# Experts' rows in eight buffers, the order of the loads changed, and the down weights issued on ScalarE's DMA queue

## The diff under test

The rows get eight buffers in place of four, and every engine's loop body holds eight experts in place of four. SyncE issues the gate and up weights of expert e+4 and then the rows of expert e+7, each once its buffer is free. The down weights leave SyncE: ScalarE issues those of expert e+3 at the end of its step, once the down product of expert e-1 is done. Weights and results keep four buffers, indexed by the expert's number modulo four; the other edits only carry the new indexing.

```diff
-    KIND, DEEP = EHID, 4
+    KIND, DEEP, LOOP = EHID, 4, 8
 
     w1 = sb("e_w1", [FIRST, DEEP, 2, KIND])
     w2 = sb("e_w2", [REST, DEEP, 2, KIND])
     wd = sb("e_wd", [ECHUNK, DEEP, ECHUNKS, DIM])
-    xb = sb("e_xb", [HALF, DEEP, 2, XCOLS])
+    xb = sb("e_xb", [HALF, LOOP, 2, XCOLS])
...
-        for e in range(2 * DEEP):
-            step(e, e // DEEP, e % DEEP)
-        with engine.Fori(2, EXPERTS // DEEP - 1) as k:
-            for b in range(DEEP):
-                step(DEEP * k + b, k, b)
-        for e in range(EXPERTS - DEEP, EXPERTS):
-            step(e, e // DEEP, e % DEEP)
+        for e in range(LOOP):
+            step(e, e // LOOP, e % LOOP)
+        with engine.Fori(1, EXPERTS // LOOP - 1) as k:
+            for b in range(LOOP):
+                step(LOOP * k + b, k, b)
+        for e in range(EXPERTS - LOOP, EXPERTS):
+            step(e, e // LOOP, e % LOOP)
...
-        return q + (b + n) // DEEP, (b + n) % DEEP
+        return q + (b + n) // LOOP, (b + n) % LOOP
+
+    def uses(q, b):
+
+        return (LOOP // DEEP) * q + b // DEEP + 1
...
-            dn = Wd.rearrange("e (j p) d -> e p j d", p=ECHUNK)
 
             def load_rows(e, b):
                 sp.dma_start(xb[:, b], rows[bass.ds(e, 1)].rearrange("e p t c -> (e p) t c")).then_inc(x_in[b], 16)
@@ -1283,26 +1286,20 @@
                 sp.dma_start(w1[:, b], up[0:FIRST]).then_inc(w_in[b], 16)
                 sp.dma_start(w2[:, b], up[FIRST:DIM]).then_inc(w_in[b], 16)
 
-            def load_down(e, b):
-                sp.dma_start(wd[:, b], dn[bass.ds(e, 1)].rearrange("e p j d -> (e p) j d")).then_inc(d_in[b], 16)
-
             for e in range(DEEP - 1):
                 load_rows(e, e)
                 load_up(e, e)
-                load_down(e, e)
             load_up(DEEP - 1, DEEP - 1)
+            for e in range(DEEP - 1, LOOP - 1):
+                load_rows(e, e)
 
             def step(e, q, b):
-                near = (b + DEEP - 1) % DEEP
-                if not beyond(e + DEEP - 1):
-                    need(sp, y_sb, e)
-                    load_rows(e + DEEP - 1, near)
                 if not beyond(e + DEEP):
                     sp.wait_ge(low_w[1], e + 1)
-                    load_up(e + DEEP, b)
-                if not beyond(e + DEEP - 1):
-                    need(sp, y_ps, e)
-                    load_down(e + DEEP - 1, near)
+                    load_up(e + DEEP, b % DEEP)
+                if not beyond(e + LOOP - 1):
+                    need(sp, y_sb, e)
+                    load_rows(e + LOOP - 1, (b - 1) % LOOP)
...
-                pe.wait_ge(d_in[b], 16 * (q + 1))
+                pe.wait_ge(d_in[b % DEEP], 16 * uses(q, b))
...
+            dn = Wd.rearrange("e (j p) d -> e p j d", p=ECHUNK)
+
+            def load_down(e, b):
+                nc.scalar.dma_start(wd[:, b], dn[bass.ds(e, 1)].rearrange("e p j d -> (e p) j d")
+                                    ).then_inc(d_in[b], 16)
+
+            for e in range(DEEP - 1):
+                load_down(e, e)
...
+                if not beyond(e + DEEP - 1):
+                    need(act, y_ps, e)
+                    load_down(e + DEEP - 1, (b - 1) % DEEP)
```

More of the change, by code:

```diff
@@ L1234, in experts @@
     d_in = [sem(f"d_in{b}") for b in range(DEEP)]
-    x_in = [sem(f"x_in{b}") for b in range(DEEP)]
+    x_in = [sem(f"x_in{b}") for b in range(LOOP)]
     high_w = [sem(f"high_w{m}") for m in range(2)]
@@ L1348, in down @@
                             pe.wait_ge(gate_sb, 2 * e + j // 2 + 1)
-                        ins = mm(PS[0:HALF, BY, tile * DIM:(tile + 1) * DIM], inter[:, b % 2, j, s], wd[:, b, j, :],
+                        ins = mm(PS[0:HALF, BY, tile * DIM:(tile + 1) * DIM], inter[:, b % 2, j, s], wd[:, b % DEEP, j, :],
                                  start=(j == 0), stop=(j == ECHUNKS - 1))
@@ L1364, in _ @@
             steps(pe, step)
-            down(EXPERTS - 1, EXPERTS // DEEP - 1, DEEP - 1)
+            down(EXPERTS - 1, EXPERTS // LOOP - 1, LOOP - 1)
         @block.scalar
@@ L1372, in high_up @@
             def high_up(q, b, m):
-                p = b % 2
+                p, d = b % 2, b % DEEP
                 if m == 0:
-                    act.wait_ge(w_in[b], 32 * (q + 1))
-                copy(pair(w1h, p, m), pair(w1, b, m), SPLIT)
-                copy(pair(w2hl[0:REST], p, m), pair(w2, b, m), SPLIT).then_inc(high_w[m], 1)
+                    act.wait_ge(w_in[d], 32 * uses(q, b))
+                copy(pair(w1h, p, m), pair(w1, d, m), SPLIT)
+                copy(pair(w2hl[0:REST], p, m), pair(w2, d, m), SPLIT).then_inc(high_w[m], 1)
             def high_rows(e, p):
@@ L1410, in low_up @@
             def low_up(e, b, m):
-                p = b % 2
+                p, d = b % 2, b % DEEP
                 dve.wait_ge(high_w[m], e + 1)
-                V.scalar_tensor_tensor(pair(w1l, p, m), pair(w1, b, m), SPLIT, pair(w1h, p, m), ALU.mult, ALU.subtract)
-                V.scalar_tensor_tensor(pair(w2hl[REST:2 * REST], p, m), pair(w2, b, m), SPLIT,
+                V.scalar_tensor_tensor(pair(w1l, p, m), pair(w1, d, m), SPLIT, pair(w1h, p, m), ALU.mult, ALU.subtract)
+                V.scalar_tensor_tensor(pair(w2hl[REST:2 * REST], p, m), pair(w2, d, m), SPLIT,
                                        pair(w2hl[0:REST], p, m), ALU.mult, ALU.subtract).then_inc(low_w[m], 1)
@@ L1430, in result @@
             def result(e, q, b):
+                d = b % DEEP
                 dve.wait_ge(x_in[b], 16 * (q + 1))
                 dve.wait_ge(y_ps, e + 1)
-                need(dve, added[b % 2], 32 * (2 * q + b // 2 - 1))
+                need(dve, added[b % 2], 32 * (LOOP // 2 * q + b // 2 - 1))
                 token, weight = xb[:, b, :, XCOLS - 1], xb[:, b, :, bass.ds(DIM + e, 1)]
-                V.tensor_scalar(tokn[:, b], token, float(SINK), None, ALU.add)
-                V.scalar_tensor_tensor(yb[:, b], PS[0:HALF, BY, 0:2 * DIM].rearrange("p (t d) -> p t d", t=2),
+                V.tensor_scalar(tokn[:, d], token, float(SINK), None, ALU.add)
+                V.scalar_tensor_tensor(yb[:, d], PS[0:HALF, BY, 0:2 * DIM].rearrange("p (t d) -> p t d", t=2),
                                        1.0 / SPLIT, weight.broadcast_to([HALF, 2, DIM]), ALU.mult, ALU.mult
@@ L1452, in step @@
                 if not at(e, EXPERTS - 1):
-                    low_up(e + 1, (b + 1) % DEEP, 0)
+                    low_up(e + 1, b + 1, 0)
                 if not at(e, 0):
@@ L1458, in _ @@
             gate(EXPERTS - 1, 1, 1)
-            result(EXPERTS - 1, EXPERTS // DEEP - 1, DEEP - 1)
+            result(EXPERTS - 1, EXPERTS // LOOP - 1, LOOP - 1)
         @block.gpsimd
@@ L1466, in add @@
                 pool.sem_inc(carrier, 1)
-                need(pool, added[b % 2], 32 * (2 * q + b // 2))
+                need(pool, added[b % 2], 32 * (LOOP // 2 * q + b // 2))
                 pool.sem_inc(carrier, 1)
@@ L1470, in add @@
                     nc.gpsimd.indirect_dma_start(
-                        (out, out2)[b % 2][0:NTOK], bass.IndirectOffsetOnAxis(tokn[:, b, tile:tile + 1], 0),
-                        yb[:, b, tile, :], None, bounds_check=NTOK - 1, oob_is_err=False, compute_op=ALU.add
+                        (out, out2)[b % 2][0:NTOK], bass.IndirectOffsetOnAxis(tokn[:, b % DEEP, tile:tile + 1], 0),
+                        yb[:, b % DEEP, tile, :], None, bounds_check=NTOK - 1, oob_is_err=False, compute_op=ALU.add
                     ).then_inc(added[b % 2], 16)
@@ L1488, in _ @@
             steps(pool, step)
-            add(EXPERTS - 1, EXPERTS // DEEP - 1, DEEP - 1)
+            add(EXPERTS - 1, EXPERTS // LOOP - 1, LOOP - 1)
             merge()
```

## The program it belongs to

```python
xb = x[token_buf].reshape(E, CAP, H)                 # E = 128, CAP = 192, H = 192
gu = jnp.einsum('ech,ehf->ecf', xb, W_gate_up)       # f = 2 * 464
g, u = jnp.split(gu, 2, axis=-1)
inter = jax.nn.silu(g) * u
yb = jnp.einsum('eci,eih->ech', inter, W_down)
yb = yb * w_buf.reshape(E, CAP, 1)
routed = jnp.zeros((T, H), x.dtype).at[token_buf].add(yb.reshape(E * CAP, H))
```

## Baseline

| what | value |
|---|---|
| time, median of 3 runs | 4412.65 us (4406.9 to 4462.45) |
| profiled execution: its own time, its span | 4466.23 us, 4464.6 us |
| experts' stage, read from the DMA rate in the slices | from about 3230 us to the end |
| TensorE matmul busy over the span | 3860.6 us (86%) |
| VectorE, ScalarE, GpSimd busy over the span | 66%, 43%, 35% |
| rows of one expert (e_xb), KB and median time from issue to landing | 240.8 KB, 11.1 us |
| gate and up weights of one expert (e_w), two transfers | 464.0 KB, 5.6 us; 232.0 KB, 9.3 us |
| down weights of one expert (e_wd) | 348.0 KB |

### Profiler output for the unedited kernel

How to read it: one execution, slowest core, us unless ns; L and a number is a source line. 1 busy time by engine, 2 the same in 40 slices (tenths; PEclk the granted TensorE clock), 3 DMA queues, 4 the chain that set the end, 5 groups by cost and what they waited for, 6 DMA issues and landing times. The chain is left out here.

```text
span 4464.6 us, 87385 instructions
## 1 busy us (share of the span) xinstructions
PE 3860.6 (86%) x28984; PEld 3496.5 (78%) x28984; DVE 2967.8 (66%) x8125; ACT 1939.5 (43%) x5925; POOL 1562.6 (35%) x1432
## 2 busy tenths in 40 slices
PE   3777399999999999999999999999678887877773
PEld 2777378888888888888888888888667777777773
DVE  2665367778778777877877787787545555555552
ACT  1333254444445444444544444454244444444341
POOL 1444513333333333333333333333423333233331
PEclk9888699999999999999999999999889999899997
DMA  7777121000000000000000000000066666666666
GB/s 168 183 184 206 42 86 34 20 16 12 13 12 12 11 10 12 10 11 9 10 10 9 10 9 10 8 9 7 22 152 154 161 155 146 148 151 148 150 149 134
DMA packets 233919, 312.77 MB, mean 70 GB/s; under 512 B 76998, under 2 KB 175595, under 8 KB 229138
## 3 DMA queue, kind: packets, MB, share of 16 engines
q1 hardware_dynamic: 159474, 272.65, 24.2%
q0 software_dynamic: 74384, 39.33, 5.0%
HBM read 231.22 MB, written 186.39 MB: 94 GB/s over the span
## 5 line engine op out<-in xcount | busy, mean ns | idle before, releaser
L703 POOL DMA_INDIRECT xdisp<-xrow,slot x768 | 798.3, 1040 | 1224.6 <-DVE slot L1113 994.7
L923 ACT ACTIVATE probT<-PS 99x396 f32<-99x396 f32 x640 | 320.1, 500 | 715.7 <-PE PS L781 715.7
L951 ACT ACTIVATE prob<-PS,nmax 99x197 f32<-99x197 f32 x1280 | 530.7, 423 | 221.7 <-DVE nmax L1140 219.9
L1140 DVE TENSOR_REDUCE nmax<-PS 99x2 f32<-99x394 f32 x640 | 358.5, 560 | 197.4 <-PE PS L771 188.7
L771 PE MATMUL PS<-kT,qT 128*99 128x198 f32 x2048 | 447.9, 341 | 0.9 <-ACT prob L951 0.9
L731 PE MATMUL PS<-probT,vn 99*32 99x198 f32 x2048 | 439.8, 337 | 3.7 <-ACT probT L923 3.7
L823 PE MATMUL PS<-k_wsd,inter 116*99 116x192 f32 x2048 | 379.6, 329 | 0.6 <-DVE inter L1033 0.6
L771 PEld LDWEIGHTS PS<-kT,qT 128*99 128x99 f32 x2048 | 313.1, 165 | 84.4 <-ACT prob L951 41.9
L781 PEld LDWEIGHTS PS<-k_ident,prob 99*99 99x99 f32 x2560 | 310.0, 166 | 83.4 <-DVE prob L1029 42.0
L1349 PE MATMUL PS<-e_wd,e_inter 116*96 116x192 f32 x2048 | 371.3, 336 | 0.5 <-DVE e_inter L1427 0.5
L1029 DVE TENSOR_TENSOR prob<-prob,invs 99x394 f32<-99x394 f32 x640 | 360.6, 563 | 6.9
(11 more groups left out here) (218 smaller groups left out, 10368.5 us busy)
## 6 DMA issues: line engine op xcount, KB each, us to landing
e_w<-in_L_ffn_W_gate_up SPq DMA_DIRECT2D x128, 464.0 KB, 5.6
e_wd<-in_L_ffn_W_down SPq DMA_DIRECT2D x128, 348.0 KB
ximg<-in_x SPq DMA_DIRECT2D x24, 1568.0 KB
xdisp<-empty SPq DMA_DIRECT2D x8, 3852.0 KB, 40.0
e_xb<-xdisp SPq DMA_DIRECT2D x128, 240.8 KB, 11.1
e_w<-in_L_ffn_W_gate_up SPq DMA_DIRECT2D x128, 232.0 KB, 9.3
xdisp<-xrow,slot POOLq DMA_INDIRECT x768
out<-zeros SPq DMA_DIRECT2D x1, 9456.0 KB, 26.8
```

Source lines behind the costliest of these rows:

```text
L703: nc.gpsimd.indirect_dma_start(xdisp[:, :], bass.IndirectOffsetOnAxis(slot[0:rows, p, tile, k:k + 1], 0), xrow[0:rows, p, tile, :], None, ...
L923: return nc.scalar.activation(dst, src, ACT.Copy)
L951: ins = nc.scalar.activation(prob[:, n % 2, tile, 0:TOKENS], tiles(n % 2, ROWS, PADDED, TOKENS)[:, tile, :], ACT.Exp, bias=nmax[:, n % 2, ...
L1140: V.tensor_reduce(nmax[:, n % 2, :], tiles(n % 2, ROWS, PADDED, TOKENS), AX.X, ALU.max, negate=True).then_inc(max_ready, 1)
```

## Measured

Change in run time: +0.77%.

| | median | runs |
|---|---|---|
| before | 4427.3 us (4406.9 to 4471.34) | 20 |
| after | 4460.3 us (4447.74 to 4478.05) | 20 |
| ratio after / before | 1.0077, 95% interval 1.0057 to 1.0097 | |

The kernel became 0.8% slower; 4185 us had been forecast. The profiled execution of the kernel before was one of its longer ones, with a span of 4464.6 us, and that of the kernel after is typical with 4455.6 us, so the two traces show nearly the same length where the medians are 33 us apart. Some 12 us of that lie ahead of the experts, whose first load is issued at 3228.5 us before and 3216.3 us after.

The account below looks back on a forecast made before the run. The prediction took TensorE, held up by late rows, to bound the experts' stage. Of 2.0 us waiting an expert it took 1.8 as gain: 128 x 1.8 = 230 us, 4412.65 - 230 = about 4185 us, range 4110 to 4310 us.

Parts of the forecast that it names:

- a ring of latency, not of throughput: Experts' stage: TensorE waits 2.0 us an expert for rows, from late issue and landing, not DMA load; eight buffers open it.
- The sum of this step: Rows' loads: a lead of some 13.6 us must hold an issue of 3.0 us and a landing 11.2 us after its start.
- ScalarE's slack: Experts' stage: ScalarE works 4.0 us an expert, so the issue of the down weights should fit beside it.
- The rival that came true: DMA engines: unevenly loaded, the busiest near its limit; about 4450 us; within 2% 0.12, slower by over 2% 0.04.
- Its price: Experts' stage: with an issue of 3 us on ScalarE a step grows by 0.3 us, to about 4450 us in all.
- Its signs: Experts' stage: the wait for rows only turns into a wait for weights, with an issue of 3 us on ScalarE.
- the 230 us forecast: Experts' stage: 1.8 of the 2.0 us an expert that TensorE waits is gained, 128 x 1.8 = 230 us.
- TensorE's work: Experts' stage: TensorE's own work is 155 to 161 us in 200, 7.0 to 7.3 us an expert.

## Afterwards

### Why the prediction was wrong

**The main cause.** In both kernels the experts' stage ran at the pace of about four of the 16 DMA engines, and the change did nothing about them. The down weights lie on 116 partitions, and a load of 116 partitions is carried by about four engines: its semaphore gets five updates a load, four from its parts and one for the rest, where that of the rows gets 16. The packet records agree: in the changed kernel 4 to 6 packets of loads are in flight for 43% of the time and 12 or more for 45%. The four are not equally loaded either: their parts of a load of the down weights end 8.4, 9.4, 11.8 and 14.5 us after the issue starts in the kernel before, and why is not shown. With the same load cut into 112 and 4 partitions, and the same bytes and packets, the kernel before took 4096.1 us in place of 4418.6, 0.9258 (0.9208 to 0.9307), and the changed kernel 4106.0 us, 0.9285 (0.9231 to 0.9339). Cut into 58 and 58 it took 4866.1 us, with exactly two packets in flight half of the time. That is what the Trainium skill states in DMA: Bandwidth & Descriptors, section "Why a DMA increments its semaphore by 16 and not by 1": a DMA runs on the largest number of engines, 16 at most, that divides the slowest dimension (of size above one) of its source and of its destination. By that rule 116 gives 4, 58 gives 2 and 112 gives 16; the packets in flight and the updates of the semaphores (5, 3 for each half, and 21 for 112 and 4 together) agree with all three, though no record here names an engine, and the five updates are read as four engines and a rest, not shown to be that.

**The failed step: "a ring of latency, not of throughput".** The prediction took the wait for the rows for one of latency, because the DMA share was 0.63 to 0.64 and nothing waited for weights. The share is the mean of 16 engines, and a mean can't show that a few of them are full. The wait for rows (174.6 us in 800) was real, but it was the symptom: the rows had the shortest lead, and the part of them that falls to the full engines stood there behind the down weights. In the kernel before 14 of their 16 parts had landed 6.2 us after the issue started, and the last after 10.8 us. Their 3.0 us of issue and 11.2 us of landing were taken for a fixed latency. With the down weights spread they were 0.33 and 2.9 us, and four row buffers were enough. The sum of this step did not close either: it gave the rows a lead of one and a half steps, 13.6 us, and that is more than the 11.2 us they took, so by it they would have been in time. TensorE turned the rows as they landed in 84 of 88 cases, so the real lead was about 1.2 steps.

**What the eight buffers and the order did.** They moved the wait. With the changed kernel's down weights put back on SyncE it took 4418.2 us, 0.9996 of the kernel before (0.9965 to 1.0026), and waited for the gate and up weights (ScalarE, 175.1 us in 550) and the down weights (TensorE's weight loads, 120.3 us) in place of the rows. That the rows' wait would go was right; that time would follow was not. Once the load is spread, the whole change gains nothing either: the changed kernel took 4106.0 us and the kernel before 4096.1, with all four runs of the first above all four of the second.

**Where the loss of 0.8% comes from.** From the new queue: putting the down weights back on SyncE takes it away, 4418 in place of 4460 us. The prediction said that this issue should fit into ScalarE's slack. Behind an earlier load of the same kind it took 2.6 us in the middle and up to 10.5 us, where it had taken 0.3 on SyncE, and a ScalarE that stands in an issue can't make silu: it stood 324.4 us of 800 in this state, the gate waited 313.7 us for silu and TensorE 167.1 us for the gate. On SyncE a block as long, of 6.7 us at the gate and up weights, cost no time. The profiles of the changed kernel and of the one with the down weights back on SyncE differ by 46.8 us. 13.0 of them lie ahead of the first result, where ScalarE issues three loads of the down weights before its first work, 26 us long. The other 33.8 us lie in the 127 steps behind it, 0.27 us a step. So little of the 324.4 us is left because most of this waiting only took the place of waiting for the full engines. Why it is 0.27 us and not none is argued, not shown: no packet of the down weights was in flight for some 10% of the time in the changed kernel, and for 1% with them on SyncE, so that the engines which set the pace ran out of their main load now and then.

**The rival that came true.** The prediction named engines that are loaded unevenly, the busiest near its limit, and 4450 us for it; 4460 was measured. Its cause held. Its price came close with some luck: it had 0.3 us more a step without a working for it, and 0.27 was measured against the kernel with the down weights back on SyncE, but 13.0 us more came ahead of the first result, which it did not have. Its signs held only in part. The wait that it named, for weights, showed once the down weights were back on SyncE; in the changed kernel itself TensorE waited for the gate, behind a blocked ScalarE. Its weight was wrong: the chances stood at 0.84 for faster and 0.12 for no change beyond 2%. A reason to doubt the forecast stood in the rows: 240.8 KB that take 11.2 us to land, with 3.0 us for the issue alone, would need 1.6 us at the mean rate of 150 GB/s. The 5.6 us for the 464 KB of gate and up weights are no landing to compare with: both transfers of these weights count on one semaphore, and this is when half of its 32 updates have come. All had come after 10.1 us.

**The sizes that did hold, and those that did not.** A stage that isn't held by its loads does gain the stalls, and more than the 230 us forecast for it: 322 us with the even load in the kernel before. Most of the difference is the clock. TensorE's work had been taken as 7.0 to 7.3 us an expert, from stretches with a granted clock of 0.89 to 0.94; at 1.00 the same work would be about 6.5 us (an estimate from these rows: 154.65 us for 22 experts at 0.93). Without gaps it was granted 1.00 and is busy 200 us in 200; from the first result at 3238.7 us to the last at 4035.6 us that is 796.9 / 127 = 6.3 us an expert. The last 0.2 us is not explained. The DMA share rose to 0.88 to 0.93 at 218 GB/s, so the loads are close behind as the next limit.

### What to carry to other kernels

Before a wait for a load is met with more buffers, ask whether the engines that carry it are evenly loaded: look at the number of partitions of every frequent load, count the semaphore updates of a load and the packets in flight, and see whether a few parts of a load land much later than the others. A large load of 116 partitions was worth cutting into 112 and 4. A mean DMA share of 0.6 says nothing about the fullest engine. Issue loads whose issue may block from an engine that computes nothing, since a blocked issue stops all that stands behind it; this holds for the first loads, ahead of the loop, too.

### What the runs showed of the hardware

- The number of partitions of a load decided here on how many engines it ran. The same 348 KB an expert, in the same 464 packets, gave a whole kernel of 4096 us with 112 + 4 partitions, 4419 us with 116 and 4866 us (one run) with 58 + 58. The updates of its semaphore were 21 (counted in the changed kernel), 5 and 6 an expert, and 16 for the rows with their 96 partitions.
- A load lands with its slowest part: in the kernel before 14 of 16 parts of the rows had landed after 6.2 us, the last after 10.8; with the down weights spread all 16 landed between 2.3 and 2.9 us.
- An issue instruction isn't of fixed length. That of one load of the down weights took 0.26 to 10.5 us on ScalarE, and 0.32 us in the middle once the load was spread (112 partitions). What blocked was an issue soon behind a load on few engines in the same queue, whichever that was: the rows (3.0 us) in the kernel before, the gate and up weights (6.7 us) with eight row buffers and all loads on SyncE, the second half of the down weights itself (5.4 us) with 58 + 58, the next down weights (2.6 us) where they have ScalarE's queue to themselves.
- TensorE's granted clock was 0.81 to 0.94 in stretches with waits and 1.00, the level of 2.4 GHz, once it had none. All transfers together, the adds of GpSimd among them, then moved 218 GB/s, without a gap on TensorE.
